# Matmuls of zeros between the band tiles of an attention kernel

## The chip, the cores and the metric

The kernel runs on one core of a Trainium2 chip. The time is the device time of one launch in microseconds (us), the median of several runs. The engines are called PE (TensorE, matmuls; its weight loads are the row PEld), DVE (VectorE), ACT (ScalarE), POOL (GpSimd) and SP (SyncE, which only issues transfers here). The profile also lists the clock that was granted to PE: full is 2.4 GHz, half is 1.2 GHz, and nothing between them is granted.

## The reference

Eight sequences of 512 rows and 256 columns go through three layers, each added to its input. Cut to what matters here:

```python
for one batch element b:
    # 1. self-attention, 16 heads of 16, with relative positions clipped to +-20
    attn = softmax((q @ k.T + q @ rk2.T) / 4)        # rk2[q, k] = rel_k[clip(k - q) + 20]
    w    = attn @ v + (attn x rv2)                   # rv2[q, k] = rel_v[clip(k - q) + 20]
    x    = x + w @ Wo.T + bo
    # 2. cross-attention to a context of 1601 rows (no softmax), then a 256-1024-256 MLP
    # 3. gated feed-forward on values rounded to 4 bits in blocks of 16
```

## The kernel before, in words

Each engine has its own instruction stream, written out by hand; semaphores order them. A loop of seven iterations takes one batch element each, and the eighth is written behind the loop (`final`). An iteration goes through the self-attention by four tiles of 128 queries (16 heads each), the band stage, the output projection ("wo"), the cross-attention and the feed-forward. Scores are computed for four heads ahead (`scores`); probabilities are transposed on PE (`transpose_probs`), copied to SBUF by ACT and DVE, and multiplied with the values (`weigh`), four heads at a time.

The **band stage** adds the relative values. `transpose_band(t)` transposes the 640 band probabilities and the edge masses of tile t (five blocks, then one with `mass`) into PSUM banks 0 and 1; ACT copies bank 0 (L1143), DVE bank 1 (L1424, L1425). `weigh_band(t)` then does 10 short matmuls of 272 or 68 columns (`bdr`, `pack`, `bdv`), each shown as two instructions. DVE normalises the tile (L1430 to L1435).

Between these steps stand **slots**: `slots(("band", t))` and the like do a piece of the context work of the *next* batch element on all engines: two transposes of a context tile (PE into bank 7, ACT L995 copies it), a projection to keys (`cwk`, 512 columns, bank 6; ACT L990 copies it, ACT L1000 squares it) and, from the "wo" steps on, an accumulation into banks 4 and 5. The final iteration has no slots. ACT and DVE keep the same order of steps as PE, so ACT copies a slot's results before it copies the band tile that was transposed ahead of that slot:

```python
for t in range(T):                       # ACT
    act.activation(AT[:, t % 2, 0:4, :]..., bank(0), ACT.Copy).then_inc(fa_act, 1)   # L1143
    slots(("band", t))
```

The tile `zeros` (128x128, bf16) exists already: five matmuls an iteration write zeros from it to start an accumulation (`zero_row` is the same zeros read as 512 columns).

Of the kernel before, what the change touches and what calls it, by code (L numbers as in the profile page):

```python
# [59 lines left out]
HC = H // 2  # L60
TAB0 = HC * NREL + 5 * 4 * VD + EV + 2 * E
START_MEMSETS = 3


PARTS = 3
# [25 lines left out]
def build(nc, bass, mybir, d, out):  # L91
# [5 lines left out]
    with ctx:  # L97
        def sb(name, shape, dt=f32):
            return ctx.enter_context(nc.sbuf_tensor(name, shape, dt))
# [25 lines left out]
        zeros = sb("zeros", [128, 128], bf16)  # L125
# [119 lines left out]
        def bank(i, lo=0, hi=512, parts=128):  # L245
            return PS[0:parts, i * 512 + lo:i * 512 + hi]
# [155 lines left out]
        zero_row = zeros[:].unsqueeze(1).broadcast_to([128, 4, 128])  # L402

        def pt_slot(t, h):
            return (t * H + h) % PTS
# [138 lines left out]
        def _(sp):  # L544
# [12 lines left out]

            sp.wait_ge(setup_pool, START_MEMSETS + 1)
            for t in range(T):
# [187 lines left out]
        def _(pool):  # L747
# [87 lines left out]
            pool.wait_ge(consts_loaded, 16 * 11 + 1)  # L835
            pool.wait_ge(setup_pool, START_MEMSETS + 1)
            pool.sem_inc(waits_alone, 1)
# [140 lines left out]
        def _(act):  # L978
# [107 lines left out]
            def batch(b, final):  # L1086
# [4 lines left out]
                def exps(t, h):  # L1091
# [7 lines left out]
                    if t == 0 and h == 0:  # L1099
                        act.wait_ge(setup_pool, START_MEMSETS + 2 * (b + 1) + 1)  # L1100
                    act.wait_ge(scores_biased, u + 2)
# [505 lines left out]
        def _(pe):  # L1607
            def mm(o, l, r, start, stop, **kw):
                return pe.matmul(o, l, r, start=start, stop=stop, **kw)  # L1609

            def tr(o, i):
                return pe.transpose(o, i, ident[0:i.shape[0], 0:i.shape[0]])  # L1612

            def slot(nb, s):
                j = s + 3
                if 0 <= j < CSTEPS:
                    i, p, n = j % CT, j // CT, crows(j % CT)
                    pe.wait_ge(ct_ready, ctile(nb, i))
                    pe.wait_ge(kc_ready, cstep(nb, j - 1))
                    for c in range(2):  # L1620
                        ins = mm(bank(6, parts=n), cnT[:, i, c, 0:n], cwk[:, c, p * HALF:(p + 1) * HALF], c == 0, c == 1)
                    ins.then_inc(ck_psum, 1)
                i = s + 4
                if 0 <= i < CT:
                    n = crows(i)
                    pe.wait_ge(caff_ready, ctile(nb, i))
                    pe.wait_ge(ct_ready, ctile(nb, i - 1))
                    for c in range(2):
                        ins = tr(bank(7, c * 128, c * 128 + n), cn[0:n, i, c * 128:(c + 1) * 128])
                    ins.then_inc(ct_psum, 1)  # L1630
                if 0 <= s < CSTEPS:
                    i, n = s % CT, crows(s % CT)
                    if i == 0:
                        if s:
                            pe.wait_ge(g_act, PASSES * nb + 2)
                            pe.wait_ge(g_dve, PASSES * nb + 2)
                        for k in (4, 5):
                            mm(bank(k), zeros[:], zero_row, True, True, skip_group_check=True)
                    pe.wait_ge(cs_ready, cstep(nb, s))
                    for m in range(MP):  # L1640
                        ins = mm(bank(4 + m // 2, (m % 2) * E, (m % 2 + 1) * E), kns[0:n, s % 4, m * 128:(m + 1) * 128], cn[0:n, i, :],
                                 False, True, skip_group_check=True)
                    ins.then_inc(cg_done, 1)
# [28 lines left out]
            def transpose_x(nb):  # L1672
                for t in range(T):
                    pe.wait_ge(xn_ready, T * nb + t + 2)
                    for c in range(2):
                        i = tr(bank(2 + c, t * 128, t * 128 + 128), xn[:, t, c * 128:(c + 1) * 128])
                i.then_inc(xnT_psum, 1)
# [53 lines left out]
            pe.wait_ge(tables_ready, 7)  # L1731
            pe.wait_ge(setup_pool, START_MEMSETS + 1)
            transpose_x(0)
# [20 lines left out]
            def batch(b, final):  # L1754
                def slots(at):
                    for s in () if final else SLOTS_AT[at]:
                        slot(b + 1, s)
# [31 lines left out]
                def weigh(t, g):  # L1789

                    tile = b * T + t
                    pe.wait_ge(pt_copied[0], 3 * (tile * NG + g + 1) + 3)
                    pe.wait_ge(pt_copied[1], tile * NG + g + 2)
                    if t == 0 and g == 0:
                        pe.wait_ge(vcur_ready, (T + 1) * (b + 1) + 1)
                        pe.sem_inc(waits_alone, 1)
                    if g == 0:
                        pe.wait_ge(o_evac, tile + 1)
                        pe.wait_ge(vcur_moved, b * (T - 1) + t + 1)
                    for k in range(T):  # L1800
                        for j in range(HG):
                            h = g * HG + j
                            i = mm(PS[32 * j:32 * j + VD, 6 * 512 + g * 128:6 * 512 + (g + 1) * 128],
                                   Vcur[:, k, h, :], PTs[:, pt_slot(t, h), k * 128:(k + 1) * 128],
                                   g == 0 and k == 0, True, skip_group_check=True)
                    i.then_inc(pv_done, 1)

                def attn_pe(t, last):
                    for g in range(NG):
                        for j in range(HG):  # L1810
                            h = g * HG + j
                            if h + HG < H:
                                scores(t, h + HG)
                            elif not last:
                                scores(t + 1, h + HG - H)
                            transpose_probs(t, h)
                            if j == WEIGH_AT and g:
                                weigh(t, g - 1)
                            elif j == WEIGH_AT and t:
                                weigh(t - 1, NG - 1)  # L1820
                    if last:
                        weigh(t, NG - 1)


# [3 lines left out]
                for t in range(T):  # L1828
                    attn_pe(t, t == T - 1)
# [3 lines left out]
                def transpose_band(t):  # L1833
                    pe.wait_ge(fa_act, T * b + t + 1)
                    pe.wait_ge(fa_dve, 2 * (T * b + t) + 1)
                    pe.wait_ge(band_loaded[t], 16 * NG * (b + 1) + 1)
                    pe.wait_ge(mass_ready, (T * b + t + 1) * NG + 1)
                    band = Pband[:, t, :, :].rearrange("p h r -> p (h r)")
                    for c in range(4):
                        i = tr(bank(0, c * 128, (c + 1) * 128), band[:, c * 128:(c + 1) * 128])  # L1840
                    i.then_inc(fa_psum, 1)
                    tr(bank(1, 0, 128), band[:, 512:640])
                    tr(bank(1, 128, 256, H), mass[:, t, :]).then_inc(fa_psum, 1)

                def weigh_band(t):
                    pe.wait_ge(fa_act, T * b + t + 2)
                    pe.wait_ge(fa_dve, 2 * (T * b + t + 1) + 1)
                    pe.wait_ge(o_evac, T * b + t + 2)
                    if t >= 2:
                        pe.wait_ge(attn_ready, T * b + t)  # L1850
                    mm(bank(2 + t % 2, 0, EV), massT[0:H, t % 2, :], bdr[:], True, True, skip_group_check=True)
                    for g in range(NG):
                        mm(bank(2 + t % 2, g * HG * VD, (g + 1) * HG * VD), OT[:, t, g * 128:(g + 1) * 128], pack[:], False, True,
                           skip_group_check=True)
                    for c in range(5):
                        i = mm(bank(2 + t % 2, 3 * VD * c, 3 * VD * c + 4 * VD), AT[:, t % 2, c, :], bdv[:, c, :], False, True,
                               skip_group_check=True)
                    i.then_inc(f_psum, 1)

                transpose_band(0)  # L1860
                for t in range(T):
                    if t + 1 < T:
                        transpose_band(t + 1)
                    weigh_band(t)
                    slots(("band", t))

                def project(t):
# [157 lines left out]
            with pe.Fori(0, NB - 1) as b:  # L2025
                batch(b, False)
            batch(NB - 1, True)


# [79 lines left out]
```

## Time and profile before

| | |
|---|---|
| time, median of 3 runs | 3070.99 us (3066.73 to 3076.43) |
| the profiled execution, its time | 3086.02 us |
| its span, first to last instruction | 3084.2 us |
| PE busy, share of the span | 84% |
| mean granted PE clock | 0.931 |

An iteration takes some 368 us of the span. All starts below are from the first instruction of the profiled execution, and the second iteration, whose band stage begins at 693.0 us, is the one that is read closely.

### The profile page before, as it was taken

To read this page: it belongs to the slowest core of one execution; us is meant where nothing else is said; L and a number is where in the kernel's file an instruction comes from. 1 tells how busy PE (TensorE), PEld (TensorE's weight loads), DVE (VectorE), ACT (ScalarE), POOL (GpSimd) and SP (SyncE) were. 2 spreads that over 40 slices of the span, in tenths; PEclk is the share of its full clock that TensorE was granted. 3 is DMA by queue.
4 is the path that set the end of the run, shared out by engine and by line. 5 is a ranking of instruction groups with operands and counts; after the bars stand their busy time and mean duration, and the time that the engine had idled before them with its cause. 6 is when DMAs were issued, how large, how long until landed. Compare 5 with 4: busy or idle time off the path is not lost.

```text
span 3084.2 us, 49423 instructions
## 1 busy us (share of the span) xinstructions
PE 2588.2 (84%) x14852; PEld 1783.0 (58%) x14884; DVE 1706.1 (55%) x3890; ACT 1170.5 (38%) x2089; POOL 1217.3 (39%) x977
## 2 busy tenths in 40 slices
PE   3687899778997789968999789987899778997867
PEld 1365567555665556655566565655566555665635
DVE  5736544566455664555646565466544566456535
ACT  1236323372234523345333542336223362234511
POOL 2443244433444245342544324443344433444231
PEclk8799899998999999998999989999899998999989
DMA  8609100780018700394005830069100880028600
GB/s 234 134 16 191 54 1 18 161 189 22 1 54 169 168 1 7 77 185 122 1 7 116 187 80 1 7 147 202 34 1 23 165 197 5 1 64 173 129 1 7
DMA packets 471337, 258.35 MB, mean 84 GB/s; under 512 B 211870, under 2 KB 467126, under 8 KB 468022
## 3 DMA queue, kind: packets, MB, share of 16 engines
q1 hardware_dynamic: 437990, 249.32, 36.0%
q10 hardware_dynamic: 33024, 5.24, 1.9%
q8 instruction: 139, 2.28, 0.3%
q14 instruction: 184, 1.51, 0.2%
HBM read 129.15 MB, written 125.35 MB: 83 GB/s over the span
## 4 chain that ended last, share of the span: by engine, by line
PE 53%; DMA 16%; SPq 10%; issue 7%; DVE 7%; ACT 4%; POOL 2%; ACTq 0%; DVEq 0%; POOLq 0%
PE PS L1609 48%; DMA prob_scr<-arena 10%; PE PS L1612 4%; SPq L578 3%; DMA q_scr<-arena 3%; DMA bias_scr<-arena 3%; SPq L599 2%; SPq L587 2%; ACT arena L1102 1%; ACT arena L1109 1%; SPq L682 1%; SPq L631 1%; POOL rstd L429 1%; POOL arena L799 1%; SPq L676 1%
## 5 line engine op out<-in xcount | busy, mean ns | idle before, releaser
L1609 PE MATMUL PS<-arena 128*17 128x128 f32 (+5 forms) x6624 | 749.8, 314 | 171.5 <-ACT arena L1102 158.6
L1609 PEld LDWEIGHTS PS<-arena 128*17 128x17 f32 (+2 forms) x6656 | 504.9, 125 | 374.7 <-ACT arena L1102 180.3
L1612 PE MATMUL PS<-ident,arena 128*128 128x128 f32 (+1 forms) x3312 | 543.6, 294 | 138.3 <-DVE arena L1306 40.5
L1612 PEld LDWEIGHTS PS<-ident,arena 128*128 128x128 f32 (+1 forms) x3312 | 411.2, 151 | 297.6 <-issue 120.9
L1385 DVE CUSTOM_DVE_ANT_0 PS<-PS,arena 128x512 f32<-128x512 f32 x512 | 347.5, 706 | 262.5 <-DMA arena<-bias_scr 157.8
L1102 ACT ACTIVATE arena<-PS,nmax 128x512 f32<-128x512 f32 x512 | 344.5, 700 | 234.0 <-DMA prob_scr<-arena 193.2
L1609 PE MATMUL PS<-cwk,arena 128*128 128x512 f32 (+1 forms) x832 | 421.3, 631 | 2.6 <-ACT arena L995 2.6
L429 POOL TENSOR_TENSOR crn<-crn,mhalf 128x8 f32<-128x8 f32 (+1 forms) x208 | 373.1, 1800 | 112.8 <-DVE crn L1294 111.3
L990 ACT ACTIVATE arena<-PS 128x512 f32<-128x512 f32 (+1 forms) x208 | 124.2, 597 | 614.7 <-PE PS L1609 614.7
L876 POOL TENSOR_TENSOR arena<-arena,mass_mask 128x512 f32<-128x512 f32 x128 | 163.8, 1280 | 377.9 <-ACT arena L1102 367.7
L1109 ACT ACTIVATE arena<-PS 128x512 f32<-128x512 f32 x384 | 237.0, 618 | 12.5 <-PE PS L1609 11.0
L1609 PEld LDWEIGHTS PS<-cwk,arena 128*128 128x128 f32 (+1 forms) x832 | 162.8, 201 | 132.0 <-issue 118.5
L429 POOL TENSOR_TENSOR rn<-rn,mhalf 128x16 f32<-128x16 f32 x32 | 93.0, 2907 | 288.8 <-DVE rn L1486 288.8
L775 POOL TENSOR_TENSOR arena<-tail_mask,arena 128x512 f32<-128x512 f32 x128 | 133.6, 1049 | 152.7 <-DMA bias_scr<-arena 136.5
L429 POOL TENSOR_TENSOR crs<-crs,mhalf 128x1 f32<-128x1 f32 (+1 forms) x104 | 62.4, 600 | 326.4 <-DVE crs L1285 326.4
L1292 DVE TENSOR_REDUCE css<-arena 128x8 f32<-128x512 f32 (+1 forms) x208 | 141.7, 681 | 85.8 <-ACT arena L1000 85.5
L1313 DVE TENSOR_TENSOR arena<-arena,crn 128x512 f32<-128x512 f32 (+1 forms) x208 | 142.5, 685 | 64.7 <-POOL crn L429 63.1
L429 POOL TENSOR_TENSOR rstd<-rstd,mhalf 128x4 f32<-128x4 f32 (+1 forms) x48 | 44.7, 931 | 254.7 <-DVE rstd L442 168.2
L1609 PE MATMUL PS<-cwq,arena 128*128 128x512 f32 x256 | 122.8, 624 | 14.4 <-DVE arena L1479 7.2
L1000 ACT ACTIVATE arena<-arena 128x512 f32<-128x512 f32 (+1 forms) x208 | 131.1, 630 | 3.6
L1609 PE MATMUL PS<-wdT,arena 128*128 128x256 f32 (+1 forms) x384 | 99.1, 401 | 33.9 <-ACT arena L1201 24.1
L1609 PE MATMUL PS<-arena,w 128*128 128x512 f32 x256 | 118.4, 608 | 7.2 <-DVE arena L1527 7.2
(161 smaller groups left out, 3567.2 us busy)
## 6 DMA issues: line engine op xcount, KB each, us to landing
arena<-bias_scr SPq DMA_DIRECT2D x128, 336.0 KB, 5.1
prob_scr<-arena SPq DMA_DIRECT2D x128, 336.0 KB, 5.2
bias_scr<-arena SPq DMA_DIRECT2D x128, 256.0 KB, 5.6
q_scr<-arena SPq DMA_DIRECT2D x128, 128.0 KB
arena<-q_scr SPq DMA_DIRECT2D x128, 128.0 KB, 5.3
arena<-k_scr SPq DMA_DIRECT2D x16, 768.0 KB, 11.8
arena<-prob_scr SPq DMA_DIRECT2D x128, 80.0 KB, 3.9
arena<-far_scr SPq DMA_DIRECT2D x16, 546.0 KB, 8.0
```

The source lines that it names most:

```text
L429: pool.tensor_tensor(x, x, mhalf[0:x.shape[0], 0:x.shape[1]], ALU.pow).then_inc(done, 1)
L775: pool.tensor_tensor(Eb[:, eb_slot(t, g), :, :], tail_mask[:].unsqueeze(1).broadcast_to([128, HG, 128]), bcast(Rb[:, t, g * HG:(g + 1) * H ...
L876: pool.tensor_tensor(prod[:], P[:, (g % 2) * HG:(g % 2 + 1) * HG, t * 128 + BAND:t * 128 + BAND + 128], mass_mask[:].unsqueeze(1).broadcas ...
L990: act.activation(kns[0:n, j % 4, :], bank(6, parts=n), ACT.Copy).then_inc(kc_ready, 1)
L1000: act.activation(csq[0:crows(j % CT), j % 2, :], kns[0:crows(j % CT), j % 4, :], ACT.Square)\
L1102: act.activation(P[:, (g % 2) * HG + j, PAD:PAD + S], bank(j), ACT.Exp, bias=nmax[:, j:j + 1], scale=-1.0).then_inc(probs_ready, 1)
L1109: act.activation(PTs[:, pt_slot(t, h), :], bank(t_bank(t, h)), ACT.Copy).then_inc(pt_copied[0], 1)
L1292: st(dve.tensor_reduce(css[0:n, j % 2, :], csq[0:n, j % 2, :].rearrange("p (h c) -> p h c", c=XD), AX.X, ALU.add))
L1313: dve.tensor_tensor(k, k, bcast(crn[0:n, j % 2, :], XD), ALU.mult).then_inc(cs_ready, 1)
L1385: dve.tensor_tensor_reduce(out=bank(j), in0=bank(j), in1=Wz[:, at:at + S], scale=-0.25, scalar=BIG, op0=ALU.add, op1=ALU.min, accum_out=nm ...
L1609: return pe.matmul(o, l, r, start=start, stop=stop, **kw)
L1612: return pe.transpose(o, i, ident[0:i.shape[0], 0:i.shape[0]])
```

## The change

PE issues 34 more matmuls an iteration, each of 128x128 zeros with 512 columns of zeros: 4 into bank 0 ahead of the last `weigh` of attention, 6 into bank 4 ahead of the first band transposes, and 8 into bank 4 behind `weigh_band(t)` for t = 1, 2 and 3. Nobody reads what they write. Other engines' streams are as they were.

```diff
+IDLE_MATMULS = (4, 6, 8)
...
+                def keep_clock(k, n):
+                    for _ in range(n):
+                        mm(bank(k), zeros[:], zero_row, True, True, skip_group_check=True)
+
                 def attn_pe(t, last):
...
                     if last:
+                        keep_clock(0, IDLE_MATMULS[0])
                         weigh(t, NG - 1)
...
+                keep_clock(4, IDLE_MATMULS[1])
                 transpose_band(0)
                 for t in range(T):
                     if t + 1 < T:
                         transpose_band(t + 1)
                     weigh_band(t)
+                    if t:
+                        keep_clock(4, IDLE_MATMULS[2])
                     slots(("band", t))
```

PE's stream at the end of attention before the change: the last probabilities' transposes, the last `weigh` (17x128), then the transposes of band tile 0.

```order
L1612 MATMUL PS<-ident,arena 128x128 x4
L1792 ISA
L1793 REGISTER_ALU
L1609 MATMUL PS<-arena 17x128 x16
L1831 ISA
L1835 ISA
L1612 MATMUL PS<-ident,arena 128x128 x5
```

The same place with the change (lines are one higher; ISA and REGISTER_ALU rows hold the waits).

```order
L1613 MATMUL PS<-ident,arena 128x128 x4
L1610 MATMUL PS<-zeros 128x512 x4
L1793 ISA
L1794 REGISTER_ALU
L1610 MATMUL PS<-arena 17x128 x16
L1838 ISA
L1610 MATMUL PS<-zeros 128x512 x6
L1842 ISA
L1613 MATMUL PS<-ident,arena 128x128 x5
```

Four zeros come ahead of the wait of `weigh`, six between `weigh` and the wait of the first band transposes.

PE's stream from `weigh_band(2)` to the slot behind `weigh_band(3)` before the change: `bdr`, `pack`, `bdv`, then the slot's projection (`cwk`) and its transposes.

```order
L1609 MATMUL PS<-bdv,arena 128x68 x5
L1619 ISA
L1609 MATMUL PS<-cwk,arena 128x512 x2
L1626 REGISTER_ALU
L1612 MATMUL PS<-ident,arena 128x128 x2
L1846 REGISTER_ALU
L1847 ISA
L1609 MATMUL PS<-bdr,arena 128x272
L1609 MATMUL PS<-pack,arena 128x68 x4
L1609 MATMUL PS<-bdv,arena 128x68 x5
L1619 REGISTER_ALU
L1609 MATMUL PS<-cwk,arena 128x512 x2
```

The same place with the change.

```order
L1610 MATMUL PS<-bdv,arena 128x68 x5
L1610 MATMUL PS<-zeros 128x512 x8
L1620 ISA
L1610 MATMUL PS<-cwk,arena 128x512 x2
L1627 REGISTER_ALU
L1613 MATMUL PS<-ident,arena 128x128 x2
L1853 REGISTER_ALU
L1854 ISA
L1610 MATMUL PS<-bdr,arena 128x272
L1610 MATMUL PS<-pack,arena 128x68 x4
L1610 MATMUL PS<-bdv,arena 128x68 x5
L1610 MATMUL PS<-zeros 128x512 x8
```

Eight zeros stand between `weigh_band(2)` and the slot's projection, ahead of that projection's wait, and eight more behind `weigh_band(3)`; nothing is put between the slot's transposes and `weigh_band(3)`.

## Rows read from the trace of the kernel before

**Rows 1.** The page: engines' busy time, and the granted clock in 40 slices.

```profile
PE 2588.2 (84%) x14852; PEld 1783.0 (58%) x14884; DVE 1706.1 (55%) x3890; ACT 1170.5 (38%) x2089; POOL 1217.3 (39%) x977
...
PEclk8799899998999999998999989999899998999989
```

**Rows 2.** Stretches of iteration 2: length, busy times (instructions), PE clock, DMA share, GB/s.

```profile
690.60:703.60 13.00, 10.07 (x100) 7.84 (x96) 6.29 (x21) 3.61 (x7) 1.83 (x3) 1.00 0.57 166
703.60:713.80 10.20, 9.70 (x30) 6.79 (x31) 4.62 (x16) 0.17 (x1) 1.45 (x2) 0.50 0.01 2
...
717.20:724.10 6.90, 6.90 (x22) 4.91 (x23) 2.77 (x9) 0.00 (x0) 0.59 (x2) 0.51 0.00 0
```

**Rows 3.** Band stage, first band transposes to first "wo" matmul, iterations 2, 6 and 7.

```profile
693.60:726.20 32.60, 26.74 (x120) 18.96 (x117) 14.10 (x45) 5.71 (x13) 5.31 (x6) 0.74 0.17 53
...
2167.80:2203.20 35.40, 30.89 (x119) 22.21 (x116) 14.29 (x45) 5.65 (x13) 5.29 (x6) 0.61 0.16 49
2538.20:2572.10 33.90, 28.51 (x119) 19.79 (x117) 14.21 (x45) 5.71 (x13) 5.29 (x6) 0.65 0.17 51
```

**Rows 4.** Timeline of PE in iteration 2: start, length, instruction, idle before and releaser.

```profile
692.01 1.07 PE L1609 MATMUL PS<-arena 128*17 128x128 f32 x32 [0.76 <-ACT arena L1109]
693.01 0.77 PE L1612 MATMUL PS<-ident,arena 128*128 128x128 f32 x5
...
694.54 0.74 PE L1612 MATMUL PS<-ident,arena 128*128 128x128 f32 x5 [0.66 <-DVE arena L1425]
...
695.32 0.72 PE L1609 MATMUL PS<-bdr,arena 16*128 16x272 f32 x2
...
698.03 0.71 PE L1612 MATMUL PS<-ident,arena 128*128 128x128 f32 x5
...
702.43 0.43 PE L1612 MATMUL PS<-ident,arena 128*128 128x128 f32 x2 [0.78 <-DVE arena L1306]
704.10 1.32 PE L1612 MATMUL PS<-ident,arena 128*128 128x128 f32 x5 [1.24 <-ACT arena L1143]
...
710.67 3.51 PE L1609 MATMUL PS<-cwk,arena 128*128 128x512 f32 x4
714.01 0.38 PE L1612 MATMUL PS<-ident,arena 128*128 128x128 f32 x2
716.41 0.69 PE L1609 MATMUL PS<-bdr,arena 16*128 16x272 f32 x2 [2.01 <-ACT arena L1143]
...
724.18 0.82 PE L1612 MATMUL PS<-ident,arena 128*128 128x128 f32 x6
726.18 1.13 PE L1609 MATMUL PS<-wo_s,arena 128*128 128x256 f32 x4 [1.18 <-ACT arena L1149]
727.14 1.88 PE L1609 MATMUL PS<-cwk,arena 128*128 128x512 f32 x4
728.86 0.60 PE L1612 MATMUL PS<-ident,arena 128*128 128x128 f32 x4
...
733.68 0.59 PE L1609 MATMUL PS<-zeros 128*128 128x512 bf16 x2
734.11 1.89 PE L1609 MATMUL PS<-arena 128*128 128x256 f32 x8
```

**Rows 5.** Timeline of ACT: the copies between the slot and `weigh_band(3)`.

```profile
714.29 0.60 ACT L990 ACTIVATE arena<-PS 128x512 f32<-128x512 f32 x1 [10.52 <-PE PS L1609]
...
715.57 0.60 ACT L1143 ACTIVATE arena<-PS 128x512 f32<-128x512 f32 x1
```

**Rows 6.** Timeline of PE in the later slots of iteration 2.

```profile
754.77 3.67 PE L1609 MATMUL PS<-arena 128*128 128x256 f32 x8 [0.17 <-DVE arena L1313]
```

**Rows 7.** Timeline of PE in the band stage of the final iteration.

```profile
2917.78 0.72 PE L1609 MATMUL PS<-bdr,arena 16*128 16x272 f32 x2
...
2921.97 1.06 PE L1612 MATMUL PS<-ident,arena 128*128 128x128 f32 x4
2923.08 2.07 PE L1609 MATMUL PS<-wo_s,arena 128*128 128x256 f32 x4
```

## The prediction

> **What bounds the kernel now.** I read the page first. PE is busy for 84% of the span, far ahead of any other engine, and its clock is not full everywhere [rows 1]. Then I cut iteration 2 into stretches and asked for the clock of each. Attention ends at the full clock, but in the band stage behind it 10.2 us and then 6.9 us run at half, with PE busy nearly throughout both [rows 2]. Next I asked whether all iterations look alike: the band stage takes 32.6 us at a mean clock of 0.74 in the second, which stands for the first five, but 35.4 us at 0.61 and 33.9 us at 0.65 in the sixth and seventh [rows 3]. Last came the timeline of PE, the view that decides. The reader should see in it two kinds of time: short waits for a copy by ACT or DVE (0.76, 0.66, 0.78, 1.24 and 2.01 us), and groups that take twice as long as the same group earlier [rows 4]. PE, and the copies that it waits for, set the end of this stage; there is no other work that it overlaps with.
>
> So the stage has two prices that the change touches: half-clock work, which it could halve, and PE's own queue, into which it puts 34 instructions.
>
> **What the full clock would give back.** The band transposes and one `weigh_band` take 695.32 - 694.54 = 0.78 us and 698.03 - 695.32 = 2.71 us at the full clock; a `cwk` group takes 728.86 - 727.14 = 1.72 us [rows 4]. Together that is 5.21 us. From 704.10 to 714.01 the same three take 9.91 us [rows 4]; at the full clock 4.70 us come back. From 716.41 to 724.18, one `weigh_band` and one `cwk` group, they take 7.77 us where 2.71 + 1.72 = 4.43 would do: another 3.34 us. The most that an iteration can give is 8.04 us.
>
> **What the zeros cost.** Two of the existing zeros take 734.11 - 733.68 = 0.43 us at the full clock, 0.215 us each [rows 4]; at half I count 0.43 us each, an estimate from the doubling above. PE runs its instructions in order, so each zero holds up whatever stands behind it unless PE would have waited there anyway. Place by place, at the full clock:
>
> - Four ahead of the last `weigh`: 0.86 us into a wait of 0.76 us [rows 4]. Cost 0.10 us. The clock is full there already [rows 2], so nothing is gained.
> - Six ahead of the first band transposes: 1.29 us. These transposes follow `weigh` at 693.01 without a wait [rows 4], so nothing covers them. PE's next wait, for DVE's copy L1425 of this very tile, moves along with them and absorbs nothing. Cost 1.29 us.
> - Eight behind `weigh_band(1)`: 1.72 us into a wait of 0.78 us for DVE L1306 [rows 4]. Cost 0.94 us. The wait of 1.24 us that follows hangs on the slot's transposes (ACT copies them before it copies the band tile), so it moves too.
> - Eight behind `weigh_band(2)`: the `cwk` group follows at 710.67 without a wait [rows 4]. Cost 1.72 us. The 2.01 us wait behind it doesn't cover this: ACT L990 has to copy what `cwk` wrote, and only then comes L1143, which PE waits for [rows 5]. The whole chain starts later.
> - Eight behind `weigh_band(3)`: again a `cwk` group without a wait follows. Cost 1.72 us.
>
> The sum is 5.77 us; the 0.215 us of a zero hold its weight load too. So an iteration gains 8.04 - 5.77 = 2.27 us, if the clock stays full throughout. DVE, ACT, POOL and the transfers get no new work; their waits on PE move with PE. The DMA engines are idle in the half-clock stretches [rows 2], so no transfer bounds them.
>
> **Does the clock stay full?** The zeros stand behind `weigh_band`, but the longest wait, 2.01 us ahead of `weigh_band(3)`, gets none: PE's stream has no zeros between the slot's transposes and that step. With the stretch ahead of it repaired, I expect the clock to hold until there and then to fall once for a short time, over `weigh_band(3)` or the zeros behind it. The price of one short half-clock stretch is bounded below by nothing (it may meet only a wait) and above by 3.34 + 1.72 = 5.06 us (all of the second stretch, with its eight zeros at half). Nearest is the dip later in this iteration, where one group of 8 matmuls took 3.67 us [rows 6] and its like 1.89 us [rows 4]: 1.78 us. I take that, because it too is a single dip behind one wait. Net gain of an iteration: 2.27 - 1.78 = 0.49 us.
>
> A rule speaks against the change here. The Trainium skill (TensorE: Matmul & The Clock Gate, "HAM oscillation — how this bites in real kernels") tells of the clock falling at long waits for transfers between bursts of matmuls. By that rule the waits of this stage are too short to matter, zeros in them repair nothing, and the change only costs. This trace disagrees in part: the clock was full until 703.6 and fell there, after PE had met no wait above 1.24 us since the end of attention [rows 2, 4].
>
> **The sum.** Seven iterations at 0.49 us: -3.4 us. The sixth and seventh stages are 35.4 - 32.6 = 2.8 and 33.9 - 32.6 = 1.3 us longer than the second [rows 3]; repaired, they should be like the others: -4.1 us. The final iteration has no slots, hence few waits: its zeros cost 0.10 + 1.29 + 3 x 1.72 = 6.55 us. Half-clock work that they repair: `weigh_band(3)`, 2921.97 - 2917.78 = 4.19 us against 2.71; four transposes, 2923.08 - 2921.97 = 1.11 us against 0.60; one output projection, 2.07 us against 1.13 [rows 4, 7]. That gives 2.9 us back: +3.6 us net. Together -3.9 us. The profiled execution took 3086.02 us, 15 above the median of the timed runs; a difference carries over, so 3082.1 us profiled and **3067 us** as a median. 0.3% of this time is 9.2 us, about what a measurement of this kernel can tell from no change (its three runs lie 9.7 us apart).
>
> **The rivals.**
>
> *A: the clock never falls in the band stage.* For it: the five places are spread over the stage, and PE then has a wait above 1 us only twice. Against it: the 2.01 us wait. Time: 7 x -2.27 - 4.1 + 3.6 = -16.4 us, 3055 us.
>
> *B: the second half of the stage stays at half clock, slower.* The uncovered 2.01 us wait, followed by the short `bdr`, `pack` and `bdv` matmuls, lets the clock fall for as long as now; the first stretch is repaired, the second not, and its eight zeros take 3.44 us. An iteration then costs 0.10 + 1.29 + 0.94 + 1.72 + 3.44 - 4.70 = +2.79 us: 7 x 2.79 - 4.1 + 3.6 = +19 us, 3090 us. It decides once the dip costs over 2.27 us an iteration. For it: today's second stretch begins just behind that wait [rows 2, 4]. Against it: PE would come to that wait from a full clock.
>
> *C: zeros do not hold the clock.* Both stretches stay at half: 0.10 + 1.29 + 0.94 + 3.44 + 3.44 = 9.2 us an iteration, and 0.10 + 1.29 + 1.72 + 1.72 + 3.44 = 8.3 us in the final one, +73 us, 3144 us. The rule of the Trainium skill cited above would make this of the change. No row of before shows zeros in a stage of low activity, so it isn't excluded; that the clock fell after short waits speaks against it.
>
> **How the numbers follow.** My forecast (one short dip, its own range 3058 to 3078) gets 0.38, A 0.33, B 0.24, C 0.05. A is faster by over 0.3%, and so is the edge of the forecast's case (0.03); B and C are slower, less the part of B whose dips are shorter (0.03), which falls within: faster 0.36, same 0.38, slower 0.26. The range reaches down past A to 3045, since stages as bad as the sixth may be commoner in other runs, and up to 3088, which leaves out C and half of B.
>
> **What would show it.** In the profile after: 272 more zeros, at 0.215 us each where the clock is full. The mean clock of the band stage should rise from 0.74 to about 0.9, and the stage shrink from 32.6 to some 32.1 us. `bdr` to the slot after `weigh_band(2)` should take 2.7 us, not 5. The 0.76 us and 0.78 us waits should be gone and the 2.01 us wait still there, with any half-clock stretch right behind it. In the final iteration the stage should be longer by 3 to 4 us. The prediction is wrong if the clock stays at half in the first stretch, if it holds past the 2.01 us wait, or if time moves in the feed-forward or attention, which the change doesn't touch.

## The result and the profile after

| | before | with the 34 zeros |
|---|---|---|
| time, median of 42 runs each, on the same chips | 3077.81 us (3063.76 to 3086.91) | 3084.97 us (3072.53 to 3102.24) |
| ratio of the times | | 1.0024 (95% interval 1.0015 to 1.0033) |
| profiled execution, span | 3084.2 us | 3088.9 us |
| mean granted PE clock | 0.931 | 0.943 |

The change makes the kernel 0.24% slower, some 7 us. That lies within the 0.3% that the prediction called no change, and within its range, but with the other sign: 4 us less had been forecast, 7 us more came, and the interval of the ratio leaves out 1. Chips differ by about 1% (the kernel before took 3041 us in the median on one of the chips used below and 3078 us on those of the table), so below each kernel is compared with the kernel before by the ratio on its own chip.

The page after, the lines that answer to [rows 1]: PE has 272 instructions more, and the clock dips less.

```profile
PE 2608.2 (84%) x15124; PEld 1781.6 (58%) x15156; DVE 1704.3 (55%) x3890; ACT 1170.5 (38%) x2089; POOL 1217.3 (39%) x977
...
PEclk8799999999999999989999899998999999999989
```

The band stage of all eight iterations after (length, busy times, PE clock), cut as in [rows 3], from the first block with `mass` on:

```profile
324.84:356.90 32.06, 26.98 (x144) 17.91 (x141) 13.97 (x45) 5.61 (x12) 5.00 (x6) 0.89 0.16 51
692.96:723.30 30.34, 25.28 (x143) 16.98 (x140) 14.14 (x45) 5.61 (x12) 5.30 (x6) 0.94 0.17 53
1057.80:1088.20 30.40, 25.33 (x143) 16.73 (x141) 14.13 (x45) 5.61 (x12) 5.31 (x6) 0.94 0.16 54
1429.60:1463.30 33.70, 28.63 (x143) 18.74 (x141) 14.14 (x45) 5.61 (x12) 5.30 (x6) 0.85 0.16 48
1801.60:1835.30 33.70, 28.65 (x143) 18.72 (x141) 14.14 (x45) 5.61 (x12) 5.29 (x6) 0.85 0.16 49
2173.00:2205.10 32.10, 27.02 (x144) 17.92 (x142) 14.14 (x45) 5.61 (x12) 5.29 (x6) 0.89 0.17 52
2542.60:2573.00 30.40, 25.32 (x144) 16.73 (x142) 14.14 (x45) 5.61 (x12) 5.29 (x6) 0.94 0.17 54
2907.20:2927.30 20.10, 19.27 (x129) 13.78 (x126) 6.24 (x20) 2.79 (x6) 0.00 (x0) 1.00 0.01 2
```

In the seven iterations of the loop the stage takes 31.8 us in the mean, where it took 33.2 us before (32.3 to 33.0 in five, 35.4 and 33.9 in two). So the clock did rise, from 0.74 in most to 0.85 to 0.94, and the stage is 1.4 us shorter. But these windows begin behind the six zeros. What the change put ahead of them shows in the timeline of PE in iteration 2 (start, length, instruction, idle before and releaser):

```profile
689.15 1.03 PE L1610 MATMUL PS<-zeros 128*128 128x512 bf16 x4
690.11 1.07 PE L1610 MATMUL PS<-arena 128*17 128x128 f32 x32
691.11 1.47 PE L1610 MATMUL PS<-zeros 128*128 128x512 bf16 x6
692.42 0.71 PE L1613 MATMUL PS<-ident,arena 128*128 128x128 f32 x5
...
704.99 0.72 PE L1610 MATMUL PS<-bdr,arena 16*128 16x272 f32 x2
...
707.70 1.89 PE L1610 MATMUL PS<-zeros 128*128 128x512 bf16 x8
709.43 1.88 PE L1610 MATMUL PS<-cwk,arena 128*128 128x512 f32 x4
711.14 0.38 PE L1613 MATMUL PS<-ident,arena 128*128 128x128 f32 x2
713.54 0.69 PE L1610 MATMUL PS<-bdr,arena 16*128 16x272 f32 x2 [2.01 <-ACT arena L1144]
...
716.94 2.83 PE L1610 MATMUL PS<-zeros 128*128 128x512 bf16 x8
719.61 1.88 PE L1610 MATMUL PS<-cwk,arena 128*128 128x512 f32 x4
721.33 0.82 PE L1613 MATMUL PS<-ident,arena 128*128 128x128 f32 x6
```

The six zeros delay the transposes by 692.42 - 691.11 = 1.31 us, the eight delay `cwk` by 1.73 us, and the 2.01 us wait is still there, with half clock behind it: the last eight take 719.61 - 716.94 = 2.67 us. So what the stage gains, 1.4 us an iteration, goes to the zeros ahead of it. In the profiles the first stage begins 0.4 us later than before, the seven iterations from there to the final stage take 0.4 us longer, and from the final stage to the end, with 3 x 8 zeros more at the full clock (20.1 us in place of 16.7 for the stage), it takes 3.9 us longer: together the 4.7 us between the two spans.

Iterations 4 and 5 are the longest. PE in iteration 4:

```profile
1440.85 0.76 PE L1613 MATMUL PS<-ident,arena 128*128 128x128 f32 x5 [1.24 <-ACT arena L1144]
...
1442.30 1.85 PE L1610 MATMUL PS<-pack,arena 128*128 128x68 f32 x8
1443.94 2.34 PE L1610 MATMUL PS<-bdv,arena 128*128 128x68 f32 x10
1446.07 3.49 PE L1610 MATMUL PS<-zeros 128*128 128x512 bf16 x8
1449.40 1.88 PE L1610 MATMUL PS<-cwk,arena 128*128 128x512 f32 x4
...
1456.24 3.52 PE L1610 MATMUL PS<-zeros 128*128 128x512 bf16 x8
1459.60 1.88 PE L1610 MATMUL PS<-cwk,arena 128*128 128x512 f32 x4
```

The clock falls twice, once behind the wait of 1.24 us and once behind that of 2.01 us, and both times the eight zeros run at half: 1449.40 - 1446.07 = 3.33 us and 1459.60 - 1456.24 = 3.36 us instead of 1.73. The `cwk` group behind them is at the full clock again.

Iteration 6 shows that the first of the two dips can come alone. PE there, and at the end of the stage in iteration 1:

```profile
2185.06 0.72 PE L1610 MATMUL PS<-bdr,arena 16*128 16x272 f32 x2
...
2194.55 0.38 PE L1613 MATMUL PS<-ident,arena 128*128 128x128 f32 x2
2196.95 0.69 PE L1610 MATMUL PS<-bdr,arena 16*128 16x272 f32 x2 [2.01 <-ACT arena L1144]
...
2203.07 0.82 PE L1613 MATMUL PS<-ident,arena 128*128 128x128 f32 x6
```

```profile
345.41 0.69 PE L1610 MATMUL PS<-bdr,arena 16*128 16x272 f32 x2 [2.01 <-ACT arena L1144]
...
354.87 0.82 PE L1613 MATMUL PS<-ident,arena 128*128 128x128 f32 x6
```

From `bdr` over the eight zeros and `cwk` to the slot's transposes it is 711.14 - 704.99 = 6.15 us at the full clock behind the 1.24 us wait (iteration 2), and 2194.55 - 2185.06 = 9.49 us in iteration 6. Behind the 2.01 us wait it is 2203.07 - 2196.95 = 6.12 us at the full clock (iteration 6), 721.33 - 713.54 = 7.79 us in iteration 2 and 354.87 - 345.41 = 9.46 us in iteration 1. So a dip costs 1.7 or 3.3 us, and these make up all the lengths of the stage:

| iterations | stage, us | dip behind the 1.24 us wait | dip behind the 2.01 us wait |
|---|---|---|---|
| 2, 3, 7 | 30.3 to 30.4 | none | 1.7 |
| 1 | 32.1 | none | 3.3 |
| 6 | 32.1 | 3.3 | none |
| 4, 5 | 33.7 | 3.3 | 1.7 |

In the mean of the seven the dips behind the 2.01 us wait cost 1.7 us an iteration and those behind the 1.24 us wait 1.4 us.

### The profile page after: what moved, and what is told of

The parts are those of the page before. It is cut to its first block, busy times and chain, and to the rows that moved or that the text cites. A ratio compares the mean times of both kernels' runs of the same rounds, so it can differ in the third digit from the quotient of the medians.

```text
span 3088.9 us, 49960 instructions
## 1 busy us (share of the span) xinstructions
PE 2608.2 (84%) x15124; PEld 1781.6 (58%) x15156; DVE 1704.3 (55%) x3890; ACT 1170.5 (38%) x2089; POOL 1217.3 (39%) x977
## 4 chain that ended last, share of the span: by engine, by line
PE 57%; DMA 14%; SPq 8%; issue 7%; DVE 7%; ACT 4%; POOL 2%; ACTq 0%; DVEq 0%; POOLq 0%
PE PS L1610 53%; DMA prob_scr<-arena 9%; PE PS L1613 5%; SPq L579 2%; SPq L600 2%; DMA q_scr<-arena 1%; DMA bias_scr<-arena 1%; SPq L588 1%; ACT arena L1103 1%; DMA arena<-bias_scr 1%; DVE arena L480 1%; SPq L683 1%; POOL rstd L430 1%; ACT arena L1110 1%; SPq L677 0%
## 5 line engine op out<-in xcount | busy, mean ns | idle before, releaser
L1610 PE MATMUL PS<-cwk,arena 128*128 128x512 f32 (+1 forms) x832 | 402.3, 607 | 2.5 <-ACT arena L996 2.5
L1610 PE MATMUL PS<-wdT,arena 128*128 128x256 f32 (+1 forms) x384 | 99.1, 400 | 33.9 <-ACT arena L1202 24.1
```

## The experiments

Two theories were set against each other. **Theory 1**: the place decides. A zero is free where PE would have waited, and there it keeps the clock over the wait; elsewhere it costs its length, and waits that are left open drop the clock again. **Theory 2**: the zeros hold the clock by their number, wherever they stand. Ratios are against the kernel before on the same chip. An edit is shown against the changed kernel, unless the text names another run.

**Without the six.**

```diff
-                keep_clock(4, IDLE_MATMULS[1])
```

> Without the six zeros ahead of the first band transposes; the four and the eights stay. Theory 1 (a zero pays only where PE would have waited; elsewhere it costs its own length, and these six lie on PE's path while the clock is full): 8 x 1.29 = 10 us less than the changed kernel, so some 3 us below the kernel before (ratio 0.998 to 1.000), with the clock of the band stage as in the changed kernel (0.85 to 0.94). Theory 2 (every group of zeros helps to hold the clock, the six too): half-clock work comes back at the start of the band stage, its clock falls to 0.74 to 0.85, and the time is no better than that of the changed kernel (ratio 1.002 or more).

Measured: ratio 1.0010 (0.9992 to 1.0028). The clock of the stage is 0.89 in six of seven iterations, so nothing came back to half at its start, against theory 2. But the gain of 10 us that theory 1 expected is not resolved: the stage takes 32.0 us in six iterations and 33.7 in one, 0.4 us more in the mean than with the six, because the dip behind the 2.01 us wait is of the longer kind, 3.3 us, in six iterations, and in one with the six. Whether the six have to do with that isn't shown. The time is between the two expectations.

**In the loop alone.**

```diff
-                    for _ in range(n):
+                    for _ in range(0 if final else n):
```

> The 34 zeros in the loop alone, none in the final iteration. Theory 1: the final iteration gets back what the change cost it in the profiles, 181.7 - 177.8 = 3.9 us, the loop stays as in the changed kernel: 3.9 us less, ratio to before 1.001. Rival (the loss lies in the seven iterations, the final one only differs by chance): no change that can be seen, ratio 1.002 to 1.003.

Measured: ratio 1.0015 (1.0001 to 1.0030), what theory 1 expects, though too near to 1.0024 to tell from it. The profile tells: the final iteration's stage takes 2904.82 - 2889.85 = 14.97 us in place of 20.1, at the full clock without any zeros; the same instructions took 16.7 us in the profile of before. The loop is that of the changed kernel, so this is a second execution of it: the stage takes 32.0, 33.7, 30.3, 30.4, 30.3, 30.4 and 32.0 us, mean 31.3, and here one iteration, the second, has a dip behind the 1.24 us wait, all seven one behind the 2.01 us wait.

**The four and the first eight.**

```diff
-                keep_clock(4, IDLE_MATMULS[1])
...
-                    if t:
+                    if t == 1:
                         keep_clock(4, IDLE_MATMULS[2])
```

> The four and the eight behind weigh_band(1) alone: the six and the eights behind weigh_band(2) and (3) are out. Theory 1: 1.29 + 1.72 + 1.72 = 4.73 us an iteration come back; the eight that stand at a wait repair the first half-clock stretch, and a later dip is left that costs up to the 3.34 us of today's second stretch. So 1.4 to 4.7 us an iteration below the changed kernel, and 4.7 in the final one: 15 to 38 us less, ratio to before 0.990 to 0.997. Theory 2: without the later eights the second stretch is at half again, and the first one falls as well: 8 us above the kernel before or more, ratio 1.002 to 1.005.

Measured: ratio 0.9911 (0.9888 to 0.9934), 27 us faster than before with 12 zeros an iteration where 34 lose 7 us. The ratio lies where theory 1 has it. Four of the seven band stages take 27.0 or 27.1 us, the others 29.8 and twice 33.5; in those two the clock falls in the first `weigh_band` already, ahead of the eight zeros:

```profile
321.50:348.60 27.10, 22.02 (x128) 15.19 (x126) 13.97 (x45) 5.72 (x13) 4.99 (x6) 0.94 0.21 64
684.10:717.60 33.50, 28.42 (x128) 20.28 (x125) 14.29 (x45) 5.66 (x13) 5.08 (x6) 0.75 0.17 51
```

**Only the later eights**, the opposite half (with the four, without the six).

```diff
-                keep_clock(4, IDLE_MATMULS[1])
...
-                    if t:
+                    if t > 1:
                         keep_clock(4, IDLE_MATMULS[2])
```

> The four and the eights behind weigh_band(2) and (3) alone, in every iteration: the two groups that stand at no wait. Theory 1: they cost 2 x 1.72 = 3.44 us an iteration, or up to twice that where the clock is half, and repair at most part of the half-clock work, which the uncovered waits of 0.78 to 2.01 us bring back: between 3 us below and 3 us above the kernel before an iteration, ratio 0.994 to 1.008, far above the run with the eight behind weigh_band(1) alone (0.991). Theory 2 (later eights do the work): ratio 0.990 or below.

Measured: ratio 1.0044 (1.0028 to 1.0059). That is inside the range of theory 1 and far from theory 2: the eights without a wait make the kernel slower on their own. Its band stage takes 34.3 us in the mean, where it took 33.2 us before.

**Zeros only in PE's waits**, in the loop alone.

```diff
-                keep_clock(4, IDLE_MATMULS[1])
...
                     if t + 1 < T:
+                        if t == 2:
+                            keep_clock(4, 5)
                         transpose_band(t + 1)
+                    else:
+                        keep_clock(4, 9)
                     weigh_band(t)
-                    if t:
-                        keep_clock(4, IDLE_MATMULS[2])
+                    if t == 1:
+                        keep_clock(4, 4)
...
                 def project(t):
+                    if t < 2:
+                        keep_clock(4, 5)
```

> In the loop alone, zeros only where PE waits for a copy: 4 ahead of the last weigh, 4 behind weigh_band(1), 5 ahead of the transposes of band tile 3, 9 ahead of weigh_band(3), 5 ahead of each of the first two output projections; none of the six and of the two eights without a wait. Theory 1: every zero lies in a wait (0.76, 0.78, 1.24, 2.01, 1.18 and 1.32 us), costs nothing or a tenth, and the whole stage runs at the full clock: the 8.04 us of an iteration come back nearly whole, 45 to 58 us below the kernel before, ratio 0.981 to 0.986, clock of the band stage 0.95 or more. Theory 2 (it takes zeros behind the short matmuls of weigh_band, as many as the change has, to hold the clock): the clock still falls in the second half of the stage, and the gain is under 3 us an iteration, ratio 0.993 or more.

Measured: ratio 0.9823 (0.9796 to 0.9849), 54 us faster. The band stage takes 24.6 to 24.9 us in all seven iterations, always at the full clock, 7.9 us less than the 32.6 of most iterations before. Its window in iteration 3, and PE at the wait that the change had left open:

```profile
1040.90:1065.60 24.70, 23.62 (x143) 15.68 (x140) 13.68 (x45) 5.65 (x13) 3.99 (x6) 1.00 0.22 69
```

```profile
1056.64 0.38 PE L1613 MATMUL PS<-ident,arena 128*128 128x128 f32 x2
1056.86 2.10 PE L1610 MATMUL PS<-zeros 128*128 128x512 bf16 x9
1059.12 0.69 PE L1610 MATMUL PS<-bdr,arena 16*128 16x272 f32 x2 [0.16 <-issue]
```

From the slot's transposes to `bdr` it is 1059.12 - 1056.64 = 2.48 us, with the nine zeros, against 716.41 - 714.01 = 2.40 us without [rows 4]: nine zeros in the wait cost 0.08 us.

**The nine moved** behind `weigh_band(2)`, where PE has no wait; as many zeros as in the last run, against which the edit is shown.

```diff
-                    else:
-                        keep_clock(4, 9)
                     weigh_band(t)
...
+                    if t == 2:
+                        keep_clock(4, 9)
```

> The zeros of the run with zeros only in PE's waits, as many of them, but the nine that stood ahead of weigh_band(3), in the wait of 2.01 us, stand right behind weigh_band(2), where PE has no wait. Theory 1 (the place decides: in a wait a zero is free and holds the clock over the wait; elsewhere it costs its length and the wait still drops the clock): 9 x 0.215 = 1.9 us an iteration for the zeros and about 1.8 for a dip behind the uncovered wait, 7 x 3.7 = 26 us above that run, ratio to before 0.988 to 0.993. Theory 2 (the number of zeros in the stage decides): the same time as that run, ratio 0.982 to 0.984.

Measured: ratio 0.9942 (0.9920 to 0.9965). Theory 2 falls: with the same number of zeros two thirds of the gain are gone, even more than theory 1 expected. The stage takes 29.7 to 30.1 us, some 5.1 more. PE in iteration 2:

```profile
698.02 2.10 PE L1610 MATMUL PS<-zeros 128*128 128x512 bf16 x9
...
704.08 0.69 PE L1610 MATMUL PS<-bdr,arena 16*128 16x272 f32 x2 [2.01 <-ACT arena L1144]
704.70 1.93 PE L1610 MATMUL PS<-pack,arena 128*128 128x68 f32 x8
706.42 2.34 PE L1610 MATMUL PS<-bdv,arena 128*128 128x68 f32 x10
708.55 3.45 PE L1610 MATMUL PS<-cwk,arena 128*128 128x512 f32 x4
```

1.9 us are the nine zeros; the other 3.2 us are the dip behind the open wait, over `pack`, `bdv` and `cwk`. Theory 1 had 1.8 us for it, the prediction's price; here all seven iterations have the longer dip.

**The six back** into the run with zeros only in the waits.

```diff
+                keep_clock(4, IDLE_MATMULS[1])
                 transpose_band(0)
```

> The run with zeros only in PE's waits, and the six ahead of the first band transposes again (in the loop). Theory 1: the clock is full there with or without them, they only delay the stage by 6 x 0.215 = 1.29 us: 7 x 1.29 = 9 us above that run, ratio to before 0.984 to 0.987. Theory 2 (they help the start of the stage): the same time or less, ratio 0.982 or below.

Measured: ratio 0.9849 (0.9829 to 0.9868), 0.0026 or 8 us above that run, as theory 1 expects, but with intervals that overlap.

**The wait for the normalisation** filled too, on top of the run with zeros only in the waits.

```diff
+                    for _ in range(idle):
+                        mm(bank(0), zeros[:], zero_row, True, True, skip_group_check=True)
                     pe.wait_ge(caff_ready, ctile(nb, i))
...
-                        slot(b + 1, s)
+                        slot(b + 1, s, 16 if s == 4 else 0)
```

> The run with zeros only in PE's waits, and 16 zeros more an iteration into bank 0 where PE waits 3.44 us for the normalisation on DVE in the later slots (754.17 us in the profile of before), in the loop. Theory 1: 16 x 0.215 = 3.44 us just fill that wait, the short half-clock stretch behind it (3.67 us for 8 matmuls in place of 1.89) goes: 1.8 us an iteration, 12 us below that run, ratio to before 0.977 to 0.980. Rival (that stretch is short and later waits take up what it gives back): no change against that run, ratio 0.981 to 0.984.

Measured: ratio 0.9788 (0.9762 to 0.9814), 65 us faster than before, as theory 1 expects. Its lead over the run without the 16 rests on intervals that overlap, and on the profile: the group that took 3.67 us at half [rows 6] takes 2.00 us.

```profile
1073.25 3.62 PE L1610 MATMUL PS<-zeros 128*128 128x512 bf16 x16
1076.86 0.44 PE L1613 MATMUL PS<-ident,arena 128*128 128x128 f32 x2
1077.46 2.00 PE L1610 MATMUL PS<-arena 128*128 128x256 f32 x8 [0.16 <-DVE arena L1314]
```

**The change, and nine in the wait that it left open**, aimed at the dip behind the 2.01 us wait.

```diff
                         transpose_band(t + 1)
+                    elif not final:
+                        keep_clock(4, 9)
                     weigh_band(t)
```

> The changed kernel as it is, with nine zeros more ahead of weigh_band(3), in the wait of 2.01 us that it leaves open (in the loop). Theory 1 (the dips of the clock behind that wait and over the eights are the term that was priced too low): at the full clock throughout the stage would take 32.60 - 8.04 + 0.94 + 1.72 + 1.72 = 28.9 us where the changed kernel's takes 30.4 to 33.7, mean 31.8. If all dips hang on that wait, 2.9 us an iteration, 20 us below the changed kernel, ratio to before 0.996; if the dip ahead of it (behind the wait of 1.24 us) stays in some iterations, about half of that, ratio 0.999. Theory 2 (the dips come from the eights' own places): nine more zeros change nothing or cost up to 1.9 us an iteration, ratio 1.002 to 1.007.

Measured: ratio 0.9995 (0.9981 to 1.0009), the case of theory 1 in which the earlier dip stays. Two iterations, one of each kind:

```profile
681.90:714.00 32.10, 28.96 (x153) 18.90 (x150) 14.14 (x45) 5.61 (x12) 5.30 (x6) 0.89 0.15 50
1048.30:1077.00 28.70, 25.59 (x152) 16.86 (x150) 14.12 (x45) 5.61 (x12) 5.31 (x6) 1.00 0.18 57
```

Four iterations take 28.7 us at the full clock, close to the prediction's own sum without a dip (32.60 - 8.04 + 0.94 + 1.72 + 1.72 = 28.9). Three take 32.0 or 32.1 us: the dip of 3.3 us behind the wait of 1.24 us, as often as in the changed kernel. The nine zeros take away the dip behind the 2.01 us wait in all seven and cost nothing.

**Without the four**, taken from the run with the normalisation's wait filled.

```diff
-                        keep_clock(0, IDLE_MATMULS[0])
```

> The run with zeros in PE's waits and the 16 in the normalisation's wait, without the four ahead of the last weigh of attention. Theory 1 as the prediction put it (the clock is full there already, the four gain nothing and cost 0.10 us): no change against that run, ratio to before 0.977 to 0.981. Rival (in some iterations the clock would fall over that wait, and the whole band stage then starts at half): a few us above that run in the mean, ratio 0.982 to 0.990, with band stages of more than 26 us in some iterations.

Measured: ratio 0.9780 (0.9759 to 0.9802), no difference in time that can be seen. The profile is not so plain: five stages take 24.6 to 24.9 us, but two 29.4, at a clock of 0.83.

```profile
1393.10:1422.50 29.40, 28.42 (x143) 19.46 (x141) 13.83 (x45) 5.74 (x13) 3.97 (x6) 0.83 0.21 59
```

In these two the clock falls in the first `weigh_band` (first fence, iteration 4). But it falls at the same place in two iterations of the run of the four and the first eight, where the four zeros fill the wait of 0.76 us (second fence, iteration 2, and the stretch behind it):

```profile
1391.54 1.07 PE L1610 MATMUL PS<-arena 128*17 128x128 f32 x32 [0.76 <-ACT arena L1110]
...
1396.44 2.13 PE L1610 MATMUL PS<-bdv,arena 128*128 128x68 f32 x10
```

```profile
681.51 1.03 PE L1610 MATMUL PS<-zeros 128*128 128x512 bf16 x4
682.47 1.07 PE L1610 MATMUL PS<-arena 128*17 128x128 f32 x32
...
687.37 2.11 PE L1610 MATMUL PS<-bdv,arena 128*128 128x68 f32 x10
```

```profile
687.60:697.80 10.20, 10.20 (x41) 7.82 (x41) 5.36 (x18) 0.00 (x0) 1.35 (x2) 0.50 0.36 119
```

So that it is the open 0.76 us wait which loses the clock here isn't shown. In all profiles of this study it is lost this early in 3 of 14 loop iterations without the four (the third is the sixth of before) and in 2 of 70 with them. What the four are worth in time is not settled.

## Why the prediction was wrong

- **What bounds the stage**: right. PE and its short waits bound it; with zeros in its waits of 0.76 us and more the stage falls by 7.9 us, where the prediction had at most 8.04 to give.
- **The price of the zeros**: right at the full clock. 1.31 us for the six (1.29 foreseen), 1.73 for eight without a wait (1.72), nothing to 0.1 us in a wait. That none of the three uncovered groups would hide was right too.
- **Does the clock stay full?** Here it failed. The step said: the clock holds until the open 2.01 us wait and falls once behind it, "I take 1.78 us"; the 1.24 us wait was one that only "moves too", and a dip behind it was put at nothing, for no more reason than that the stretch ahead was repaired. In the profile after, the clock fell behind the 1.24 us wait in three of the seven iterations, for 3.3 us each time with the eight zeros at half: 10 us over the loop, 1.4 us an iteration, where the whole gain foreseen was 0.49. Behind the 2.01 us wait the dips cost 1.7 us in the mean, nearly the price taken, but in part by luck: five were of 1.7 us, one of 3.3, and the sixth iteration had none, which the prediction itself had named as a sign against it. In other executions that price was too low: the second execution of the same loop, in the run in the loop alone, has 2.1 us behind the 2.01 us wait and 0.5 behind the 1.24 us wait, and the moved nine have 3.2 us. In both executions of this loop the dips together, 3.1 and 2.6 us an iteration, cost more than the 1.78 us of the one dip that was foreseen. (The 32.1 us that it named for the stage hold the zeros ahead of the windows too; without them it is 30.7 us, and 31.8 came.)
- **The sum**: of the 8.6 us between the forecast, -3.9 us, and the 4.7 us between the two spans, the dips behind the 1.24 us wait make +10.0. Those behind the 2.01 us wait make -0.7 (11.7 us over the loop for 12.5), and a full-clock stage of 28.70 us (the run with nine more zeros) for 28.94 makes -1.7. The last 1.0 us has no row of its own.
- **Four zeros that gain nothing**: they cost nothing, and the time doesn't show them; the profiles leave open whether they gain something.
- **The final iteration**: +3.9 us against +3.6, but in part by luck. The sum counted 2.9 us of half-clock work there as repaired by the zeros; in the run in the loop alone this stage ran at the full clock without any.
- **The sixth and seventh stages** being repaired: right, 32.1 and 30.4 us. Other stages are longer instead.
- **The rivals**: A (no dip) was wrong; C (zeros don't hold the clock) too, since the stage's clock rose to 0.85 and more. B had the right direction: it decides once the dips cost over 2.27 us an iteration, and they cost 3.1 (2.9 above the 28.9 us of the sum). But it had one dip of 5.06 us behind the 2.01 us wait and the first stretch always repaired; no dip of the change is longer than 3.3 us, and three lie in the first stretch. The rule of the Trainium skill that was weighed there (TensorE: Matmul & The Clock Gate, "HAM oscillation — how this bites in real kernels") puts the fall of the clock down to long waits for transfers between bursts of matmuls. The traces disagree for this stage: the clock falls behind waits of 1.24 and 2.01 us, and with zeros in these it stays full in all seven stages.

## What to carry to other kernels

A matmul of zeros that keeps PE's clock belongs directly ahead of the wait behind which it falls, as many as fill the wait: 32 to 48 an iteration there gave 1.8 to 2.1%, while 34 put mostly behind busy steps cost 0.24%. Read each candidate place in the timeline: if the instruction behind it starts without a wait, zeros there are paid in full, and at half clock twice. And give a dip a price behind each wait that stays open, not behind the longest alone: by what would run in it, the zeros included, and not by the one dip that the trace happens to show.

## What had not been expected of the hardware

- Waits of 1.24 and 2.01 us, met between short matmuls, were enough to drop the clock, though not every time: behind the 1.24 us wait it fell in three of seven iterations, behind the 2.01 us wait in six. PE then stayed at half while it was busy nearly all the time: 9.70 of 10.20 us in the kernel before [rows 2], 10.20 of 10.20 us in the run of the four and the first eight, where PE had met no wait above 0.65 us in the 19 us before.
- So a long wait isn't needed, and no run here tells the wait alone from the wait together with the short matmuls around it. What the runs show is that with zeros in the waits of the stage the clock stayed full.
- The same program's band stage takes one of a few lengths, not a spread: some 30.4, 32.1 or 33.7 us after, in one execution, by dips of 1.7 and 3.3 us. All iterations run the same instructions on PE; what decides which dip one gets was not tried.
